# Attention's product over values, turned so that queries lie on the output's partitions

## What was changed

The product over values is turned: a block of 128 columns of the probabilities (4 heads times 32 queries) is the weight, and the values with one column of ones (65 columns, or 64) are the moving side. A tile of 512 columns has 12 products of 64 or 65 columns where it had 3 of 512. The output has queries on the partitions, so the sum of a row's probabilities is one column, and a unit's reciprocal is of 128x4; one multiplication of 128x256 with that share broadcast makes the attention's output. High and low parts are split as before (ScalarE, GpSimd). For the product with Wo the head dimension must be back on the partitions: 16 products per unit (`turn_back`, with parts of the identity as the moving side, 64 columns) write both parts to the unit's bank, and VectorE copies the bank (128x512) to `att_parts`. ScalarE's packing of the sums is gone. The product with Wo of the first six units is moved from behind the last tile into tiles 41 to 46.

```diff
-    FIRST_PACK, SECOND_PACK, FIRST_HIGH, SECOND_HIGH, FIRST_LOW, SECOND_LOW = 6, 2, 1, 8, 2, 9
+    SHARE_AT, HIGH_AT, LOW_AT, TURN_AT, PARTS_AT = LAG + 1, LAG + 2, LAG + 3, LAG + 4, LAG + 5
+    def units_at(t, behind):
+        return [u for u in range(UNITS - 1) if last_tile[u] + behind == t]
+    OUTPUTS_FROM = len(tiles) - 7
...
+        def att_low(u):
+            pool.wait_ge(att_hi_set, u + 1)
+            G.tensor_tensor(att_lo[u % 2][:, :, :], att[u % 2][:, :, :], att_hi[u % 2][:, :, :], ALU.subtract).then_inc(att_lo_set, 1)
...
-        def pack(g, half):
-            act.wait_ge(probs_used, PER_GROUP * g + HALF_USED[half])
-            for b in range(2):
-                A(prob_sums[half][HD * b:HD * (b + 1), :, :].rearrange("p e (c i) -> p e c i", i=QW),
-                  head_view(o_bank[g % 2][half][HD:P, :])[:, 2 * b:2 * b + 2, :, :], ACT.Copy).then_inc(sums_packed, 1)
+        def att_high(u):
+            act.wait_ge(att_set, u + 1)
+            if u >= 2:
+                act.wait_ge(turned_back, u - 1)
+            A(att_hi[u % 2][:, :, :], att[u % 2][:, :, :], ACT.Copy).then_inc(att_hi_set, 1)
...
+        def normalize(u):
+            sums = by_block(of_unit(u))
+            dve.wait_ge(probs_used, last_tile[u] + 1)
+            V.reciprocal(share[u % 2][:, :], sums[:, :, HD]).then_inc(share_set, 1)
+            dve.wait_ge(share_set, u + 1)
+            if u >= 2:
+                dve.wait_ge(att_lo_set, u - 1)
+            V.tensor_tensor(att[u % 2][:, :, :], sums[:, :, 0:HD],
+                            share[u % 2][:, :].rearrange("p (b a) -> p b a", a=1).broadcast_to(by_query), ALU.mult).then_inc(att_set, 1)
+        def parts(u):
+            dve.wait_ge(turned_back, u + 1)
+            V.tensor_copy(att_parts[:, :, u // 2 * 2:u // 2 * 2 + 2, in_queries(u)], of_unit(u).rearrange("p (w c q) -> p w c q", w=2, c=2)).then_inc(att_split, 1)
...
-            dst = o_bank[g % 2][half][:, P * first_block(t):]
-            for i, (p, v) in enumerate(((probs_hi, v_hi), (probs_hi, v_lo), (probs_lo, v_hi))):
-                mm = MM(dst, v[:, kb, g, :], tile_view(p[r], t), start=(kb == 0 and i == 0), stop=True, skip_group_check=True)
+            dst, first = by_block(o_bank[g % 2][half]), first_block(t)
+            for i, (p, v, wide) in enumerate(((probs_hi, v_hi, HD + 1), (probs_hi, v_lo, HD), (probs_lo, v_hi, HD + 1))):
+                for b in range(first, HALF_NB):
+                    mm = MM(dst[:, b, 0:wide], p[r][:, P * (b - first):P * (b - first + 1)], v[:, kb, g, 0:wide],
+                            start=(kb == 0 and i == 0 and b == 0), stop=True, skip_group_check=True)
             mm.then_inc(probs_used, 1)
+        def turn_back(u):
+            pe.wait_ge(att_lo_set, u + 1)
+            of_parity = ident16[:, :].rearrange("p (c e i) -> p c e i", c=2, e=2)
+            for w, part in enumerate((att_hi[u % 2], att_lo[u % 2])):
+                for b in range(HALF_NB):
+                    for e in range(2):
+                        mm = MM(turned_view(u)[HD * e:HD * (e + 1), w, :, b, :], part[:, b, :], of_parity[:, :, e, :],
+                                start=(w == 0 and b == 0), stop=True, skip_group_check=True)
+            mm.then_inc(turned_back, 1)
...
         for t in range(len(tiles)):
             score(t)
             take(beside[t])
+            for u in units_at(t, TURN_AT):
+                turn_back(u)
             if SIDE_AT.get(t, AHEAD) > AHEAD:
                 side(SIDE_AT[t])
             if t >= LAG:
                 use(t - LAG)
+            if t == OUTPUTS_FROM:
+                pe.wait_ge(late_split, 1 + IC)
+            if OUTPUTS_FROM <= t < OUTPUTS_FROM + UNITS - 2:
+                outputs(*divmod(t - OUTPUTS_FROM, 2))
         for t in range(len(tiles) - LAG, len(tiles)):
             use(t)
         pe.wait_ge(late_split, LATE_PARTS)
-        for g in range(GROUPS):
-            outputs(g, 0)
-        for g in range(GROUPS):
-            outputs(g, 1)
+        outputs(GROUPS - 1, 0)
+        turn_back(UNITS - 1)
+        outputs(GROUPS - 1, 1)
```

More of the change, by code:

```diff
@@ L1517, in attention_phase @@
     table_out = sb("att_table_out", [P, 1])
[L1519 to L1522, removed]
+    by_query = [P, NB // 2, HD]
+    share = [sb(f"share{i}", [P, NB // 2]) for i in range(2)]
+    att = [sb(f"att{i}", by_query) for i in range(2)]
+    att_hi, att_lo = ([sb(f"{name}{i}", by_query, F16) for i in range(2)] for name in ("att_hi", "att_lo"))
+    att_parts = sb("att_parts", [P, 2, IC, ROWS], F16)
     x1T, fT = sb("x1T", [P, KT, ROWS]), sb("fT", [P, KT, ROWS])
@@ L1553, in attention_phase @@
     scores, probs_set, probs_split, probs_used = sem("scores"), sem("probs_set"), sem("probs_split"), sem("probs_used")
-    sums_packed, share_set = sem("sums_packed"), sem("share_set")
-    att_set, att_hi_set, att_split, last_split = sem("att_set"), sem("att_hi_set"), sem("att_split"), sem("last_split")
+    share_set, att_set, att_hi_set, att_lo_set = sem("share_set"), sem("att_set"), sem("att_hi_set"), sem("att_lo_set")
+    turned_back, att_split = sem("turned_back"), sem("att_split")
     y_sums, x1_set, f_set, f_hi_set, f_split = sem("y_sums"), sem("x1_set"), sem("f_set"), sem("f_hi_set"), sem("f_split")
@@ L1602, in attention_phase @@
     turns = before_tiles + [op for ops in beside for op in ops]
-    HALF_USED = [HALF_NB, PER_GROUP]
+    UNITS = 2 * GROUPS
+    last_tile = [max(t for t, (g, half, _) in enumerate(tiles) if 2 * g + half == u) for u in range(UNITS)]
     def max_width(i):
@@ L1617, in tile_view, with of_unit, by_block, in_queries @@
         return buffer[:, 0:P * (HALF_NB - first_block(t))]
[L1619 to L1624, removed]
-    FIRST_PACK, SECOND_PACK, FIRST_HIGH, SECOND_HIGH, FIRST_LOW, SECOND_LOW = 6, 2, 1, 8, 2, 9
+    def of_unit(u):
+        return o_bank[u // 2 % 2][u % 2]
+    def by_block(bank):
+        return bank.rearrange("p (b d) -> p b d", b=HALF_NB)
+    def in_queries(u):
+        return slice(P * (u % 2), P * (u % 2 + 1))
+    def turned_view(u):
+        return of_unit(u).rearrange("p (w c b i) -> p w c b i", w=2, c=2, b=HALF_NB)
+    SHARE_AT, HIGH_AT, LOW_AT, TURN_AT, PARTS_AT = LAG + 1, LAG + 2, LAG + 3, LAG + 4, LAG + 5
+    def units_at(t, behind):
+        return [u for u in range(UNITS - 1) if last_tile[u] + behind == t]
+    OUTPUTS_FROM = len(tiles) - 7
     def run_sync(sp):
@@ L1657, in run_pool @@
         for t in range(len(tiles)):
-            r, g, n = t % RING, t // PER_GROUP, t % PER_GROUP
+            r = t % RING
             pool.wait_ge(probs_set, t + 1)
@@ L1663, in run_pool @@
                             ).then_inc(probs_split, 1)
-            if g and n in (FIRST_LOW, SECOND_LOW):
-                outputs_low(g - 1, (FIRST_LOW, SECOND_LOW).index(n))
-            elif t >= LATE_FROM:
+            for u in units_at(t, LOW_AT):
+                att_low(u)
+            if t >= LATE_FROM and not units_at(t, LOW_AT):
                 next(late, None)
@@ L1695, in row @@
               m_bank[turns.index(("row", i)) % 2][0:1, :], ACT.Copy).then_inc(row_set, 1)
-        def pack(g, half):
-            act.wait_ge(probs_used, PER_GROUP * g + HALF_USED[half])
-            if g:
-                act.wait_ge(share_set, 2 * (2 * (g - 1) + half + 1))
-            for b in range(2):
-                A(prob_sums[half][HD * b:HD * (b + 1), :, :].rearrange("p e (c i) -> p e c i", i=QW),
-                  head_view(o_bank[g % 2][half][HD:P, :])[:, 2 * b:2 * b + 2, :, :], ACT.Copy).then_inc(sums_packed, 1)
[L1707 to L1710, removed]
+        def att_high(u):
[3 more added lines that the diff above has]
+            A(att_hi[u % 2][:, :, :], att[u % 2][:, :, :], ACT.Copy).then_inc(att_hi_set, 1)
         for j in range(AHEAD):
@@ L1724, in run_act @@
                 side_high(SIDE_AT[t])
[L1725 to L1730, removed]
+            for u in units_at(t, HIGH_AT):
+                att_high(u)
             for op, i in beside[t]:
@@ L1733, in run_act @@
                     row(i)
-        outputs_high(GROUPS - 1, 0)
-        pack(GROUPS - 1, 1)
+        att_high(UNITS - 1)
         A(table_out[:, :], ident[:, 0:1], ACT.Gelu)
-        outputs_high(GROUPS - 1, 1)
         def hidden_of(q):
@@ L1828, in run_dve @@
         for t in range(len(tiles)):
-            g, n = t // PER_GROUP, t % PER_GROUP
             take(beside[t])
@@ L1832, in run_dve, with att_low @@
                 side_low(SIDE_AT[t - 1])
[L1833 to L1840, removed]
+            for u in units_at(t, SHARE_AT):
+                normalize(u)
+            for u in units_at(t, PARTS_AT):
+                parts(u)
+        def att_low(u):
+            dve.wait_ge(att_hi_set, u + 1)
+            V.tensor_tensor(att_lo[u % 2][:, :, :], att[u % 2][:, :, :], att_hi[u % 2][:, :, :], ALU.subtract).then_inc(att_lo_set, 1)
         def residual(q):
@@ L1855, in gated_low @@
```

(28 more changed lines are left out.)

## The computation

```python
att = jnp.einsum('bhqd,bhkd->bhqk', q, k) / math.sqrt(HEAD_DIM)
att = att + slopes[None, :, None, None] * rel[None, None, :, :]
att = jnp.where(causal[None, None, :, :], att, -jnp.inf)
att = jax.nn.softmax(att, axis=-1)
out = jnp.einsum('bhqk,bhkd->bhqd', att, v)
out = out.transpose(0, 2, 1, 3).reshape(Bx, Tx, INNER)
return out @ Wo.T
...
x = x + _L0_attn_ref(_L0_cond_ref(x, cond_1024, ...), ...)
```

## Baseline

| | us |
|---|---|
| time, median of 3 runs (lowest to highest) | 282.12 (281.43 to 282.48) |
| span of the profiled execution, slowest core | 280.6 |

### Profiler output for the unedited kernel

The page is one execution under the profiler, slowest core; times in us unless marked ns, Lnnn a source line. Parts: engine busy times, 40 slices in busy tenths (PEclk is TensorE's granted clock), DMA queues, the critical chain, the costliest instruction groups (busy, mean ns, idle before and its releaser), DMA issues. The chain is left out here.

```text
span 280.6 us, 6481 instructions; the slowest of 8 cores (276.3 to 280.6 us)
## 1 busy us (share of the span) xinstructions
PE 233.3 (83%) x2475; PEld 158.0 (56%) x2475; DVE 200.3 (71%) x548; ACT 170.5 (61%) x404; POOL 108.8 (39%) x186
## 2 busy tenths in 40 slices
PE   0289999998989999888998738689778979968886
PEld 0046666666668877676776614446344444433775
DVE  4568767775469999767777605886996986865654
ACT  3557676776766684444794125358765957878431
POOL 3343000005510008655455300125756997769100
PEclk9999999999999999999999968969887997999999
DMA  5899300000000000000000000000000000000001
GB/s 114 209 256 290 95 2 0 2 0 4 1 2 2 1 0 2 4 2 2 2 2 4 2 9 2 0 0 2 0 0 0 4 0 0 2 0 2 2 2 37
DMA packets 7642, 7.47 MB, mean 27 GB/s; under 512 B 2358, under 2 KB 6134, under 8 KB 7606
## 3 DMA queue, kind: packets, MB, share of 16 engines
q1 hardware_dynamic: 6768, 6.20, 8.6%
q10 hardware_dynamic: 838, 0.79, 1.0%
HBM read 6.73 MB, written 0.26 MB: 25 GB/s over the span
## 5 line engine op out<-in xcount | busy, mean ns | idle before, releaser
L1662 POOL TENSOR_TENSOR probs_lo<-probs,probs_hi 128x512 f16<-128x512 f32 (+3 forms) x48 | 43.9, 923 | 44.3 <-ACT probs_hi L1722 43.0
L1789 DVE TENSOR_REDUCE peak<-att_bank 128x1 f32<-128x512 f32 (+3 forms) x48 | 25.6, 548 | 10.9 <-PE att_bank L1959 9.2
L1721 ACT ACTIVATE probs<-att_bank 128x512 f32<-128x512 f32 (+3 forms) x48 | 23.7, 494 | 14.0 <-PE att_bank L1986 9.5
L1722 ACT ACTIVATE probs_hi<-att_bank 128x512 f16<-128x512 f32 (+3 forms) x48 | 23.6, 492 | 0.0
L732 ACT ACTIVATE off<-gru_bank 128x128 f16<-128x128 f32 x32 | 8.9, 278 | 24.1 <-PE gru_bank L1420 21.1
L1956 PE MATMUL att_bank<-k_a,q_a 67*128 67x512 f16 (+3 forms) x48 | 17.2, 374 | 6.2 <-DVE peak L1789 5.3
L1983 PE MATMUL att_bank<-q_a,k_a 97*128 97x512 f16 (+3 forms) x48 | 17.1, 356 | 2.6 <-ACT q_a L1694 1.9
L1816 DVE RECIPROCAL share<-prob_sums 128x128 f32<-128x128 f32 x16 | 14.7, 937 | 6.0 <-ACT prob_sums L1704 5.9
L1182 PE MATMUL gru_bank<-xT_hi,w_hi 128*128 128x512 f16 x24 | 8.2, 497 | 12.5 <-ACT w_hi L589 12.5
L1031 DVE SCALAR_TENSOR_TENSOR off_rh<-gru_bank,by_r 128x128 f16<-128x128 f32 x32 | 9.3, 290 | 11.7 <-PE gru_bank L1230 11.7
L2004 PE MATMUL att_bank<-probs_hi,v_hi 128*128 128x512 f16 (+3 forms) x48 | 16.7, 348 | 0.8 <-POOL probs_lo L1662 0.8
(11 more groups left out here) (348 smaller groups left out, 768.1 us busy)
## 6 DMA issues: line engine op xcount, KB each, us to landing
xT<-in_xT SPq DMA_DIRECT2D x2, 512.0 KB, 7.1
wo_raw<-in_woT SPq DMA_DIRECT2D x2, 512.0 KB, 8.8
w_raw<-in_W ACTq DMA_DIRECT2D x1, 512.0 KB, 9.4
w_raw<-in_W SPq DMA_DIRECT2D x1, 512.0 KB, 6.2
wq_raw<-in_wqT SPq DMA_DIRECT2D x1, 512.0 KB, 7.5
w_raw<-in_w1T SPq DMA_DIRECT2D x1, 512.0 KB, 7.5
w_raw<-in_w2T SPq DMA_DIRECT2D x1, 512.0 KB, 10.0
w_raw<-in_U ACTq DMA_DIRECT2D x1, 256.0 KB, 9.7
```

What stands on the lines that cost most here:

```text
L1662: G.tensor_tensor(tile_view(probs_lo[r], t), tile_view(probs[r], t), tile_view(probs_hi[r], t), ALU.subtract).then_inc(probs_split, 1)
L1721: A(tile_view(probs[r], t), tile, ACT.Exp, scale=SCORE_SCALE)
L1722: A(tile_view(probs_hi[r], t), tile, ACT.Exp, scale=SCORE_SCALE).then_inc(probs_set, 1)
L1789: V.tensor_reduce(peak[:, c, g, qb:qb + 1], m_bank[turns.index(("max", i)) % 2][:, 0:max_width(i)], AX.X, ALU.max).then_inc(peak_done, 1)
```

## A guess before measuring

No engine alone was taken to set the pace, but a chain through VectorE, TensorE and GpSimd from 165 us on; -4 us in the loop and -2 behind the last tile made -6: 276.0 us, between 271.0 and 281.0.

## On the chip

Change in run time: +3.6%.

The changed kernel took 292.13 us (median of 4 runs) where the kernel before took 281.77 us beside it: the ratio is 1.036, 95% interval 1.033 to 1.039. It is slower by 10 us. One of the four runs (301.61 us) fell in a slower state of the chip, and the ratio is that of the others.

The account below looks back on a forecast made before the run.

Parts of the forecast that it names:

- -4 us in the loop of tiles: Loop of tiles: -4.5 product over values, -4.4 reciprocals, -1 packing, +2.5 new VectorE work, +2 turning, +1.5 waiting: -4 us.
- -2 us behind it: Behind the last tile: two reciprocals (1.77 us) go, turning and copy (1.3) come, early products no longer queue: -2 us.
- +1.5 for TensorE waiting for GpSimd's low part before each turning: In the loop's sum: TensorE waits for GpSimd's low part before each turning, +1.5 us.
- strongest rival: Turning waits for GpSimd's low part, seven waits of 1.5 us, chain moves to GpSimd: 285 us; chance of slower 0.08.
- Small products with a weight each at 32 ns: TensorE's product over values: about 32 ns each against 54 ns for 128 columns; 432 cost 14 us instead of 23.
- lose 9 us of work and get 4 back for the turning: TensorE: product over values 9 us less, 128 turning products at 32 ns bring 4 us back.
- VectorE 14 us less: VectorE: reciprocals and multiplications go, small reciprocal, multiplication (0.45) and copy (0.65) come: 1.8 us less a unit, 14 in all.
- The early place of six of the eight products with Wo: In the loop TensorE gets six early products with Wo at 0.65 us, 4 us.
- half the product's saving (4.5): In the loop: product over values 9 us cheaper, of which the chain holds half, 4.5 us.
- the reciprocals (4.4): In the loop: VectorE's reciprocals leave the chain, 4.4 us less (3.8% of the chain).
- ScalarE's packing (1): In the loop: ScalarE's packing goes, about 1 us less on the chain.

## Looking back

### Why the prediction was wrong

The main cause: the turn-back stands where its input is not ready. The turn-back is the set of 16 products that brings a unit's attention output, head dimension first, back for the product with Wo; it needs the low part that GpSimd subtracts (`att_lo`). The changed order lets TensorE come to each of the seven turn-backs in the loop right after the scores of a tile, while GpSimd still has the tile before to subtract (1.16 us) and then attention's low part (0.67 us). TensorE sat idle 13.6 us in all, 1.9 us each, and the other engines, which wait for its scores, waited longer too. With the turn-backs two tiles later, nothing else changed, the wait was 0.3 to 0.7 us in all and the kernel took 281.5 us instead of 292.1. With the same number of products in the same place, on a constant that is ready, it took 281.0 us. With GpSimd's low part one subtraction earlier the wait was 5.3 us and the time 280.6 us (one run).

Point by point:

- The forecast said 276 us, from -4 us in the loop of tiles and -2 us behind it; measured were 292.1 us. The step that failed is one term of the sum: "+1.5 for TensorE waiting for GpSimd's low part before each turning" was 13.6 us. It was put down as a total of 1.5 us, though the same text priced its strongest rival, the turning that waits, at seven times 1.5 us and 285 us. The rival had the right mechanism and was still too small: 1.9 us each, and the products behind a wait ran at the lower clock (0.62 us for 512 columns where they took 0.38 us). The rival's chance, 0.08, was the error: that two GpSimd operations (1.16 and 0.67 us) stand between the exponential of the tile before and the turn-back could be read from the order of the lists and the durations alone.
- Small products with a weight each at 32 ns: measured 31 ns (twelve in 0.37 us). Right. The forecast had TensorE lose 9 us of work and get 4 back for the turning; between the two kernels that have reductions for the small operations on the maxima (told below) its busy time on the slowest core fell by 6.0 us (230.2 to 224.2 us). In the changed kernel itself it did not fall, 233.3 to 233.4 us, partly because products ran at the lower clock: with the turn-backs two tiles later it was 226.2 us, with the constant 231.5 us.
- VectorE 14 us less: measured 15.6 us less (200.3 to 184.7 us), and 12.9 us between the two kernels with reductions (195.4 to 182.5 us); the new multiplication took 0.43 us and the copy 0.68 us, forecast 0.45 and 0.65. Right.
- Two us less behind the last tile: from the last product over values to the end the kernel before took 19.7 us, the changed one 19.3 us on its slowest core, at a mean clock of 0.82 in that stretch. On the two cores of the changed kernel that were granted 1.00 there it took 17.6 and 17.7 us, and with later turn-backs and reductions 17.8 us. The term was right where the clock was full; on the slowest core the gain was lost to the clock.
- The early place of six of the eight products with Wo: named as 4 us of TensorE's work in the loop, but no term of the loop's sum. That did no harm: with them put back behind the last tile the kernel took 295.1 us (one run), 3 us more.
- The work's worth by itself: the forecast was -6 us with 1.5 us of waiting in it, so -7.5 us without. Where the waits are gone and the small operations on the maxima are reductions on both sides, the kernel with the turned product took 272.1 us and the one with the old product 277.05 us: -5.0 us. So the sum over the work had the right sign and was 2.5 us too large. The shortfall is in the loop, where about -5.5 us were forecast without the waiting, and the tiles of the slowest core took 76.2 and 73.1 us, -3.1 us. How this splits among half the product's saving (4.5), the reciprocals (4.4) and ScalarE's packing (1) was not measured.
- What the forecast did not see at all: small operations of VectorE on the maxima (multiplications by a constant and maxima of 128x4, 0.17 us each) are held by GpSimd's work. In most cases the hold lasts until the GpSimd instruction at work has ended; in the kernel before twelve of them took 6.0 us on the slowest core, and as eight reductions with nothing else changed they take 1.3 us, and that kernel took 277.05 us where the kernel before took 281.5. In rare cases the hold lasts much longer: 6.02 us on one core of the kernel with the later turn-backs, which took 277.9 us where the median core took 272.1. Since the time is that of the slowest core, this kept that kernel at 281.5 us, level with the kernel before. With reductions there too the operations took 0.16 us on every core and the time was 272.1 us. The Trainium skill, on the page SBUF — State Buffer, section Who interferes with whom, says that VectorE and GpSimd share a pair of ports, that a multiplication by a constant can take them in a two-port mode (whether this one ran in it no run shows), that the one that comes second is blocked for the whole instruction of the first, and that a reduction never contends for them on this chip. These runs agree on the reduction (0.16 us, while GpSimd worked without a gap) and on the common hold (one of 0.60 us ended at 224.06 us, GpSimd's instruction at 224.03). The hold of 6.02 us differs from it: it lasted over the ends of six GpSimd instructions.

What stays open: how the time above the waits themselves (11.5 us gained for 8.3 us of waiting removed) splits between the lower clock and the refilling of the other engines' queues, as no run held the clock fixed; why one hold in many lasts over several GpSimd instructions, and whether a gap ends it or comes of it; and what the reductions would give in the changed kernel with its waits left in, which was not run.

### What to carry to other kernels

A step that is moved into a pipelined loop needs its place in every engine's list checked against its producers: count what stands in the producer's list ahead of the input and place the consumer that much later. Here two tiles were worth 10.6 us, more than the 6 us that the change was forecast to gain. When GpSimd is busy, look for short VectorE operations whose duration varies, on all cores and on single ones: many short holds cost 4.4 us in the kernel before, and one long hold on one core sets the time of the whole chip. A forecast for such operations has to count every kind that is held: here the four maxima were left out, and the gain came out larger than expected.

### What the runs showed of the hardware

- A multiplication of 128x4 on VectorE, with operands in SBUF, took 0.17 us in a gap of GpSimd's work. When it met a GpSimd subtraction it mostly ended within 0.04 us of the end of that one instruction, though GpSimd went on without a gap (0.60 us, to 224.06 against 224.03 us). In three cases it lasted over the ends of six or seven GpSimd instructions, until their row ended: 6.02 us on one core with the later turn-backs, 6.41 and 6.40 us on two cores with the turn-backs on a constant. Six maxima of 128x4 there lasted 2.15 to 2.16 us, over three. What sets the length is open.
- As a reduction the same operation took 156 to 165 ns on all cores, also while GpSimd worked for 28 us without a gap.
- Twelve such operations a core as eight reductions, with nothing else changed in the kernel before, gave 1.7% (281.5 to 277.05 us), though the longest had been 1.16 us there.
- Copies of 64x1024 f16 on VectorE, 0.42 us undisturbed, still took up to 1.04 us in the fastest kernel (272.1 us), where GpSimd was at work beside them. What they cost was not tested.
- Products of 64 or 65 columns with a new 128x128 weight each run at 31 ns at full clock, so that a turned product costs little over half of what a block of 128 columns costs in a product of 512 (54 ns).
